# Two loads at the head of the load queue change places in an eight-core two-layer gated attention kernel

## The chip, the cores and the metric

The kernel runs on all 8 cores of one Trainium2 chip, four cores on each of two dies. Every core runs the same program on its own 256 of the 2048 rows, with no exchange between cores. The metric is the device time of the slowest core in microseconds (us), the median over several runs. The engines are TensorE (PE in the rows, its weight loads PEld), VectorE (DVE), ScalarE (ACT), GpSimd (POOL) and SyncE (SP), which here does nothing but ask for transfers.

## The reference, cut to what matters

Two layers, each a gated cross attention to a short context followed by a gated mixture of experts:

```python
x = x + tanh(g_xattn[0]) * L0_xattn(layernorm(x), ctx, ctx, mask_if1, ...)
x = x + tanh(g_ffn[0])   * L0_ffn(layernorm(x), ...)      # experts choose their tokens
x = x + tanh(g_xattn[1]) * L1_xattn(ctx, layernorm(x), mask_ik0, ...)
x = x + tanh(g_ffn[1])   * L1_ffn(layernorm(x), ...)      # tokens choose their experts
```

x is (4, 512, 128), the context (4, 32, 128), 16 heads. In the first feed-forward layer every expert takes the best 256 of all 2048 rows, so each core must know the router's probabilities of all rows. Therefore each core computes the first attention for all four batches, and only what comes after the experts' choice for its own 256 rows.

## The kernel before, in words

The order of work is written out by hand: one list of stages for each of TensorE, ScalarE, VectorE and GpSimd (`ORDER`, line 83), and one list of transfers for SyncE (lines 373 to 411). Each engine works through its list in order and waits on semaphores. The rows of the four batches (a core's own batch first) stand as 128 partitions by 4 tiles by 128 columns in `X`.

SyncE's list starts so: the first half of batch one's rows (two tiles, 128 KB, line 383), the first part of the weights (`EARLY`, 221 KB, line 377 through the helper `weights_part`), the second half of batch one's rows (128 KB, line 385, semaphore `x_rest_in`), the weights `QUERIES` (224 KB), a mask (32 or 64 KB by the shape of its rows), the rows of the second batch (`x[1]`, 256 KB, line 388), and then the other weights, transposed rows and expert matrices. No transfer in the list waits for anything until the output. All go out on one queue.

`EARLY` holds the gates, the identity, the columns of biases, the transposed context and the key weights. What waits for it first on each engine:
- VectorE: stage `SC` (line 1327, scales four bias columns), the first stage of its list. Behind it in order stand `LS:0:0` (`statistics`, line 1071: four statistics of batch one's four tiles, then four aggregates on line 1074; before the third of the four a wait for `x_rest_in`, line 1068), `C4` (a copy of the context), `K` (line 1340), `LA:0:0` (`normalise`, line 1095), and `LS:0:1`, the statistics of the second batch, which waits for `x[1]`.
- TensorE: stage `K:0:0` (line 655). Ahead of it in the list stand ten products on zeroes (`ID:0:10`, line 911), which give the engine something to do, and behind it six more (`ID:1:6`) and then the turning of batch one's normalised rows (`LN:0:0`, line 703).
- ScalarE: an exponential of the gates (line 462), and behind it the deviations of batch one (line 481).
- GpSimd: the centring matrix (line 433).

So the first statistics need only `X`, but stand on VectorE behind a stage that needs `EARLY`.

Of the kernel before, what the change touches and what calls it, by code (L numbers as in the profile page):

```python
# [16 lines left out]
TB = S // 128  # L17
# [183 lines left out]
def build(nc, x, x_t, mask_t0, mask_t1, weights, w_up, w_down, w_up1, w_dn1, out):  # L201
# [15 lines left out]
    with ExitStack() as ctx:  # L217
        def sb(name, shape, dt=F32):
            return ctx.enter_context(nc.sbuf_tensor(name, shape, dt))

        def sem(name):
            return ctx.enter_context(nc.semaphore(name))
# [15 lines left out]
        X, XBT = sb("X", [128, NT, D]), sb("XBT", [128, B * S])  # L238
# [77 lines left out]
        x_rest_in = sem("x_rest_in")  # L316
# [56 lines left out]
        @block.sync  # L373
        def _(sp):
            def weights_part(n):
                at = slice(W_PARTS[n], W_PARTS[n + 1])
                sp.dma_start(W[:, at], weights[:, at]).then_inc(w_in[n], 16)

            def raw_rows(b):
                sp.dma_start(XBT[:, S * b:S * b + S], x_t[b]).then_inc(xt_in[b], 16)  # L380

            half = TB // 2
            sp.dma_start(X[:, 0:half, :], x[0][:, 0:half, :]).then_inc(x_in[0], 16)
            weights_part(EARLY)
            sp.dma_start(X[:, half:TB, :], x[0][:, half:TB, :]).then_inc(x_rest_in, 16)
            weights_part(QUERIES)
            sp.dma_start(mask0[64:96, 0:S], mask_t0[0]).then_inc(mask_in[0], 16)
            sp.dma_start(X[:, TB:2 * TB, :], x[1]).then_inc(x_in[1], 16)
            weights_part(MASKING)
            weights_part(PROJECT)  # L390
            raw_rows(0)
            sp.dma_start(mask0[64:96, S:].rearrange("k (b s) -> k b s", b=B - 1), mask_t0[1:B].rearrange("b k s -> k b s"))\
                .then_inc(mask_in[1], 16)
            sp.dma_start(wup[:], w_up).then_inc(up_in, 16)
            weights_part(CHOICE)
            sp.dma_start(X[:, 2 * TB:3 * TB, :], x[2]).then_inc(x_in[2], 16)
            raw_rows(1)
            sp.dma_start(X[:, 3 * TB:4 * TB, :], x[3]).then_inc(x_in[3], 16)
            weights_part(LAYER1)
            raw_rows(2)  # L400
            raw_rows(3)
            sp.dma_start(mask1[64:96, :], mask_t1).then_inc(mask_in[2], 16)
            for k, (f0, fn) in enumerate(FCH):
                rows = fn + (k == NF - 1)
                sp.dma_start(wdn[0:rows, k, :, :], w_down[f0:f0 + rows]).then_inc(dn_in, 16)
            sp.dma_start(wdn1[:], w_dn1).then_inc(dn1_in, 16)
            sp.dma_start(wup1[:], w_up1).then_inc(up1_in, 16)
            for j in range(OT):
                sp.wait_ge(y_done[j], 1)
                sp.dma_start(out_dram[:, j, :], Y[:, j, :]).then_inc(y_out, 16)  # L410
            sp.wait_ge(y_out, 16 * OT)
# [1116 lines left out]
```

## Time and profile before

| what | us |
|---|---|
| median of the runs before | 110.25 (110.06 to 110.29, 3 runs) |
| the profiled execution, own time | 110.54 |
| span of its slowest core, core 4 | 108.8 |
| spans of its eight cores | 106.7 to 108.8 |

The span runs from a core's first to its last instruction; the 1.74 us between span and time lie around the program and hold no instruction. Times in the rows count from the start of the span. The landing time of a transfer is counted from the start of its issue on SyncE to the arrival of its last byte, and is printed to 0.1 us.

### The profile page before, as it was taken

What the parts mean: (1) busy time and instruction counts of PE and PEld (TensorE: products, weight loads), DVE (VectorE), ACT (ScalarE), POOL (GpSimd) and SP (SyncE); (2) the same over time, 40 slices, a digit from 0 to 9 for tenths busy, and PEclk for the clock granted to TensorE, in tenths of its full rate; (3) what the DMA queues carried; (4) which work ended last, traced back from release to release, by engine and by line L of the source; (5) the groups of instructions that cost most, each with busy time, mean ns of one, the idle gap of its engine ahead of it and who ended that gap; (6) DMA issues with size and microseconds to landing.
All of it is one profiled execution on the core that took longest, in us unless ns stands there. A gap on an engine that the chain in (4) does not pass through costs nothing.

```text
span 108.8 us, 1899 instructions; the slowest of 8 cores (106.7 to 108.8 us)
## 1 busy us (share of the span) xinstructions
PE 97.7 (90%) x617; PEld 63.9 (59%) x617; DVE 78.7 (72%) x286; ACT 62.0 (57%) x136; POOL 11.6 (11%) x20
## 2 busy tenths in 40 slices
PE   6997978799899999979999899999795899689991
PEld 2243633338326567543772698888692686378890
DVE  5199989999998899689878467479497701887331
ACT  4024547470899967589935996960256226583500
POOL 3010008995000000040000000000000000000000
PEclk9999999999999999999999999999999669999999
DMA  2999999998210000000000000000000000000001
GB/s 58 195 260 224 335 309 285 359 356 264 95 47 34 3 0 0 6 0 0 0 3 0 0 6 0 0 0 0 0 0 0 6 0 0 0 3 0 6 13 35
DMA packets 3473, 7.89 MB, mean 73 GB/s; under 512 B 402, under 2 KB 1330, under 8 KB 3464
## 3 DMA queue, kind: packets, MB, share of 16 engines
q1 hardware_dynamic: 3464, 7.78, 24.2%
q8 instruction: 5, 0.08, 0.3%
q14 instruction: 4, 0.03, 0.1%
HBM read 7.65 MB, written 0.13 MB: 72 GB/s over the span
## 4 chain that ended last, share of the span: by engine, by line
PE 56%; DVE 16%; ACT 4%; issue 3%; DVEq 0%
PE bank L898 10%; PE bank L886 4%; PE bank L965 4%; PE bank L940 3%; PE bank L761 3%; PE bank L805 3%; PE bank L785 3%; PE bank L808 3%; DVE XN L1095 3%; PE bank L724 3%; PE bank L791 2%; DVE stats L1071 2%; DVE acc L1269 2%; PE bank L746 2%; PE bank L725 2%
## 5 line engine op out<-in xcount | busy, mean ns | idle before, releaser
L1103 DVE TENSOR_REDUCE mx<-bank 128x16 f32<-128x512 f32 x18 | 11.9, 681 | 1.4 <-PE bank L725 1.3
L898 PE MATMUL bank<-wdn,MID 128*128 128x256 f32 (+1 forms) x48 | 11.2, 382 | 0.0
L898 PEld LDWEIGHTS bank<-wdn,MID 128*128 128x128 f32 (+1 forms) x48 | 8.9, 190 | 1.2
L469 ACT ACT_TABLE_LOAD x7 | 9.0, 1283 | 0.1
L538 ACT ACTIVATE PT<-bank 128x512 f32<-128x512 f32 x16 | 8.3, 602 | 0.9 <-PE bank L751 0.9
L1133 DVE TENSOR_TENSOR AT<-bank,AT 128x512 f32<-128x512 f32 (+1 forms) x6 | 3.3, 556 | 7.3 <-ACT AT L554 7.2
L724 PE MATMUL bank<-KR,QR 128*128 128x512 f32 x16 | 8.1, 524 | 0.0
L481 ACT ACTIVATE log_var<-mv,eps 128x4 f32<-128x4 f32 (+1 forms) x12 | 3.6, 297 | 7.7 <-DVE mv L1074 7.5
L911 PE MATMUL bank<-idle 128*128 128x512 bf16 x18 | 6.9, 542 | 1.1 <-POOL idle L415 1.1
L1196 DVE SCALAR_TENSOR_TENSOR beats<-PRW,P,W 128x256 bf16<-128x256 f32 x16 | 7.4, 526 | 0.0
L886 PE MATMUL bank<-XT,wup 128*128 128x256 f32 (+1 forms) x24 | 7.1, 390 | 0.0
L725 PE MATMUL bank<-W,shift 128*128 128x512 bf16 x18 | 7.0, 390 | 0.0
L805 PE MATMUL bank<-W,XBT 128*128 128x136 f32 x32 | 6.4, 280 | 0.4 <-ACT TAB L596 0.4
L703 PE MATMUL bank<-W,XN 128*128 128x128 f32 x22 | 4.7, 291 | 2.2 <-DVE XN L1095 2.1
L428 POOL TENSOR_SCALAR XBT<-XBT,bo_col 128x512 f32<-128x512 f32 x4 | 6.4, 1611 | 0.2 <-POOL bo_col L437 0.2
L524 ACT ACTIVATE shift<-bank 32x512 bf16<-32x512 bf16 (+1 forms) x6 | 2.8, 472 | 6.3 <-PE bank L734 6.3
L1071 DVE BATCH_NORM_STATS2 stats<-bank 128x6 f32<-128x128 f32 x20 | 5.0, 289 | 1.8 <-PE bank L808 1.7
L808 PE MATMUL bank<-W,AT 128*128 128x136 f32 x32 | 6.3, 279 | 0.0
L1224 DVE TENSOR_SCALAR_CACHE_REDUCE unread<-TAB,cuts 128x512 bf16<-128x512 f32 (+1 forms) x8 | 5.2, 673 | 1.4 <-ACT TAB L596 1.3
L703 PEld LDWEIGHTS bank<-W,XN 128*128 128x128 f32 x22 | 2.8, 140 | 5.6 <-issue 3.9
L1095 DVE TENSOR_SCALAR XN<-X,mv,rstd 128x128 f32<-128x128 f32 x18 | 5.6, 369 | 0.3 <-ACT rstd L482 0.2
L805 PEld LDWEIGHTS bank<-W,XBT 128*128 128x128 f32 x32 | 5.1, 190 | 1.0 <-issue 0.8
(181 smaller groups left out, 210.9 us busy)
## 6 DMA issues: line engine op xcount, KB each, us to landing
XBT<-in_x_t SPq DMA_DIRECT2D x4, 256.0 KB, 12.5
wdn<-in_w_down SPq DMA_DIRECT2D x2, 512.0 KB
X<-in_x SPq DMA_DIRECT2D x3, 256.0 KB, 11.7
wup<-in_w_up SPq DMA_DIRECT2D x1, 682.0 KB, 9.5
W<-in_weights SPq DMA_DIRECT2D x1, 620.5 KB, 11.7
wdn<-in_w_dn SPq DMA_DIRECT2D x1, 576.0 KB, 21.0
wup<-in_w_up SPq DMA_DIRECT2D x1, 576.0 KB, 17.3
W<-in_weights SPq DMA_DIRECT2D x1, 456.0 KB, 12.6
```

The costliest lines, as they stand in the source:

```text
L469: act.preload_act_table_set(name)
L538: act.activation(PT[:, b % 2, c, :], bank[k][:], ACT.Exp).then_inc(read_out[k], 1)
L703: ins = pe.transpose(bank[k][:, 128 * j:128 * j + 128], rows, ident)
L724: pe.matmul(bank[k][:], rows, KR[:, at, :], start=True, stop=False)
L725: fill(k)(pe.matmul(bank[k][:], masks, w16("mask_rows"), start=False, stop=True))
L805: pe.matmul(o, XBT[:, S * b + 128 * j:S * b + 128 * j + 128], w("ident", E0), start=True, stop=False)
L808: ins = pe.matmul(o, AT[:, b % 2, t], w("wo0", E0), start=False, stop=True)
L886: fill(k)(pe.matmul(bank[k][0:fn, 0:OWN], wup[:, g, f0:f0 + fn], XT1[:, 0, :], start=True, stop=True))
L898: ins = pe.matmul(bank[k][:, 2 * D * (g % 2):2 * D * (g % 2) + 2 * D], MID[0:rows_in, NF * g + f, 128 * j:128 * j + 128], wdn[0:rows_in, f ...
L1095: dve.tensor_scalar(out_rows, rows, mv[:, t, 0:1], rstd[:, t:t + 1], ALU.subtract, ALU.mult)\
L1103: dve.tensor_reduce(mx[:, at, :], bank[k][:].rearrange("p (h k) -> p h k", h=H), AX_X, ALU.max)\
L1196: dve.scalar_tensor_tensor(beats[:, e, j, :], PRW[:, e, :], P0[:, j, e:e + 1], ties[:, j, :], ALU.subtract, ALU.is_lt).then_inc(beats_done, 1)
```

## The change

The request for the second half of batch one's rows moves one place forward, ahead of the request for `EARLY`:

```diff
@@ -381,8 +381,8 @@
 
             half = TB // 2
             sp.dma_start(X[:, 0:half, :], x[0][:, 0:half, :]).then_inc(x_in[0], 16)
+            sp.dma_start(X[:, half:TB, :], x[0][:, half:TB, :]).then_inc(x_rest_in, 16)
             weights_part(EARLY)
-            sp.dma_start(X[:, half:TB, :], x[0][:, half:TB, :]).then_inc(x_rest_in, 16)
             weights_part(QUERIES)
```

No instruction of another engine changes or moves, no transfer changes its size, and from the fourth request on SyncE's list is as before.

## Rows read from the trace of the kernel before

**Rows 1.** The cores: span and mean granted clock of four of the eight.
```profile
core 1: 108.6 us, clock 0.984
...
core 4: 108.8 us, clock 0.984
...
core 6: 106.7 us, clock 1.000
core 7: 108.7 us, clock 0.984
```
**Rows 2.** Windows, VectorE, core 4: stretch, length, busy (instructions), clock, DMA share, GB/s.
```profile
8.60:20.00 11.40, 10.77 (x32) 1.00 0.98 297
```
**Rows 3.** Timeline, VectorE, core 4: start us, length us, engine, line, work, [idle before].
```profile
5.44 0.16 DVE L1327 TENSOR_TENSOR scaled<-W 128x4 f32<-128x4 f32 x1 [2.20 <-DMA W<-in_weights]
5.52 0.92 DVE L1071 BATCH_NORM_STATS2 stats<-X 128x6 f32<-128x128 f32 x4
...
8.62 0.86 DVE L1071 BATCH_NORM_STATS2 stats<-X 128x6 f32<-128x128 f32 x4
...
77.72 0.17 DVE L1256 TENSOR_TENSOR sel<-RT,bank 128x16 f32<-128x16 f32 x1 [1.25 <-PE bank L877]
```
**Rows 4.** Timeline, VectorE, core 1: second batch's statistics, and a late stage.
```profile
8.45 0.86 DVE L1071 BATCH_NORM_STATS2 stats<-X 128x6 f32<-128x128 f32 x4
...
77.32 0.17 DVE L1256 TENSOR_TENSOR sel<-RT,bank 128x16 f32<-128x16 f32 x1 [1.25 <-PE bank L877]
```
**Rows 5.** Timeline, VectorE, core 7: wait for EARLY, then for the second batch.
```profile
5.02 0.16 DVE L1327 TENSOR_TENSOR scaled<-W 128x4 f32<-128x4 f32 x1 [1.78 <-DMA W<-in_weights]
...
8.62 0.87 DVE L1071 BATCH_NORM_STATS2 stats<-X 128x6 f32<-128x128 f32 x4 [0.39 <-DMA X<-in_x]
```
**Rows 6.** Windows, all engines, cores 4 and 6: the stretch with the low clock.
```profile
84.00:88.00 4.00, 3.63 (x19) 2.83 (x19) 2.04 (x7) 0.71 (x3) 0.00 (x0) 0.66 0.01 4
...
84.00:88.00 4.00, 3.78 (x33) 3.05 (x33) 1.81 (x7) 1.29 (x4) 0.00 (x0) 1.00 0.01 4
```
**Rows 7.** Timeline, SyncE, core 4: the issues of EARLY, second half, second batch.
```profile
1.16 0.42 SPq L377 DMA_DIRECT2D W<-in_weights  x1
1.63 0.42 SPq L385 DMA_DIRECT2D X<-in_x  x1
...
3.05 0.42 SPq L388 DMA_DIRECT2D X<-in_x  x1
```
**Rows 8.** DMA issues and line 385, core 4: us to landing of EARLY, then second half.
```profile
W<-in_weights SPq DMA_DIRECT2D x1, 221.0 KB, 4.3
...
L385 SPq DMA_DIRECT2D X<-in_x x1: 424/424/424, 1.6 to 1.6; - x1
...
DMA to landing us min/median/max: 4.3/4.3/4.3
```
**Rows 9.** Core 0: VectorE's wait for EARLY (timeline); landing of line 385.
```profile
5.22 0.16 DVE L1327 TENSOR_TENSOR scaled<-W 128x4 f32<-128x4 f32 x1 [1.98 <-DMA W<-in_weights]
...
DMA to landing us min/median/max: 3.8/3.8/3.8
```
**Rows 10.** Windows, all engines, core 4: last three columns clock, DMA share, GB/s.
```profile
2.70:5.40 2.70, 2.70 (x7) 0.76 (x5) 0.54 (x1) 0.00 (x0) 0.00 (x0) 1.00 0.96 193
```
**Rows 11.** Line 388 (second batch's rows), core 7: us to landing.
```profile
DMA to landing us min/median/max: 5.6/5.6/5.6
```
**Rows 12.** Timeline, TensorE and its weight loads, core 4, early.
```profile
4.05 0.15 PEld L911 LDWEIGHTS bank<-idle 128*128 128x128 bf16 x1 [0.28 <-issue]
4.47 0.15 PEld L911 LDWEIGHTS bank<-idle 128*128 128x128 bf16 x1 [0.28 <-issue]
...
1.09 4.45 PE L911 MATMUL bank<-idle 128*128 128x512 bf16 x10 [1.09 <-POOL idle L415]
...
6.04 1.83 PE L911 MATMUL bank<-idle 128*128 128x512 bf16 x6
```
**Rows 13.** Timeline, VectorE, core 6: the second batch's statistics.
```profile
8.02 0.87 DVE L1071 BATCH_NORM_STATS2 stats<-X 128x6 f32<-128x128 f32 x4 [0.83 <-DMA X<-in_x]
```

## The prediction, made before the changed kernel was run

> **What bounds the kernel now.** The change touches the first transfers only, so I read the profile from the start: the cores side by side [rows 1], then VectorE's timeline, because VectorE opens the chain and is nearly full for a long time after it: 10.77 of 11.40 us busy up to 20 us [rows 2]. The reader should see one wait there. VectorE's list begins with a stage that needs EARLY; on core 4 it starts at 5.44 us after 2.20 us idle on the weights [rows 3]. Everything behind it follows without a gap that a transfer ends: batch one's statistics at 5.52, the second batch's statistics at 8.62 us [rows 3].
>
> How much does that start matter 108 us later? The eight cores answer, since they start at different times. The mark I use is the start of the second batch's statistics. On core 4 it is 8.62 us and the span 108.8, a difference of 100.2; on core 1 it is 8.45 us and the span 108.6, again 100.2 [rows 1, 3, 4]; on core 7 it is 8.62 and 108.7, a difference of 100.1 [rows 1, 5]. A core that starts later ends later by as much. At a late stage the distance is still fixed to 0.2 us: 77.72 less 8.62 is 69.10 on core 4, 77.32 less 8.45 is 68.87 on core 1 [rows 3, 4]. Between the two I find no transfer that VectorE waits for on any core. So a delay of that mark goes into the time in full.
>
> Cores 0 and 6 leave the line, core 6 with a span of 106.7 [rows 1]: they do not have the stretch of lower TensorE clock between 84 and 88 us (mean 0.66 on core 4, 1.00 on core 6) [rows 6]. Six of the eight cores have that stretch.
>
> **The change, part by part.** SyncE issues the same instructions, each about 0.42 us. EARLY, now second at 1.16 us, becomes third and is issued at 1.63; the second half of the rows takes its place at 1.16 [rows 7]. From the fourth request on neither the moment of issue nor the bytes ahead change, so QUERIES, the mask, the second batch's rows and all that follow cost nothing here: what stands in front of them is the same 477 KB.
>
> *The gain.* The third statistic of batch one waits for the second half. On core 4 the four statistics take 0.92 us, those of the second batch, whose data lie ready, 0.86 [rows 3]. The gain is 0.06 us at most; on six of the other cores the four take 0.86 to 0.87 and on core 3 0.88, so there it is nothing. The second half arriving earlier than that is worth nothing, because the statistics stand behind the stage that needs EARLY.
>
> *The loss.* EARLY now lands behind 128 KB more. The trace of before does not show that landing, but it shows a near relative: the second half, which today is issued at 1.63 us, behind the same first half and the same EARLY. Its landing closes 477 KB; EARLY's landing will close the same 477 KB from the same moment of issue. On core 4 it lands 4.3 us after 1.63, at 5.93 [rows 7, 8], EARLY at 1.16 plus 4.3, which VectorE sees at 5.44 [rows 3]. The slip is 0.49 us. On core 0 it is 1.63 plus 3.8, or 5.43, less 5.22: 0.21 us [rows 9]. The eight cores lie between these two, with a mean of 0.33. A wider bound from above is the rate: 128 KB (131,072 bytes) at the 193 GB/s of that stretch is 0.68 us [rows 10]. Below, a gain is excluded, as EARLY is asked for later and behind more; the least is nothing. I take what the second half shows core by core, since it is the same bytes on the same queue, and keep 0 and 0.68 for the range.
>
> A rule speaks against taking the order of landing from the order of asking. The Trainium skill, "DMA: Bandwidth & Descriptors", section "Queues, rings and completion order", says that the data descriptors on a ring carry no barrier, so that a later one may finish first and completion is not in order for an issuing engine. By it EARLY might overtake and the slip be nothing. Here, on all eight cores, first half, EARLY and second half land in the order of asking, so the sum goes by the rows and the other case stands among the rivals.
>
> *What moves with EARLY.* SC, statistics, copy, keys and normalisation on VectorE move together. ScalarE's exponential of the gates, GpSimd's centring matrix and TensorE's K:0:0 move too, but ScalarE's next work waits for VectorE's aggregates and GpSimd's next for VectorE's tanh, so they cost nothing of their own. On TensorE the ten idle products end at 5.54 us (1.09 plus 4.45) [rows 12], so a hole of up to 0.4 us opens before K:0:0 on core 4; the six idle products behind it keep their distance to the rows they precede.
>
> *The sum on the profiled execution.* Core 4: 0.49 less 0.06, or 0.43 us, from 110.54 to 110.97. Core 1: slip 0.31, and its shorter distance (68.87) may become core 4's (69.10), so 0.3 to 0.5 more on 108.6. Core 7 gains cover: there the second batch's rows, not EARLY, set the mark (0.39 us of waiting) [rows 5]. VectorE's work from EARLY to the mark takes 3.12 us (8.62 less 5.44, less the 0.06) [rows 3], so EARLY alone would allow 8.14 on core 7 now and 8.45 with a slip of 0.31, still under 8.62: core 7 stays. The profiled execution lies 0.29 us over the median and its core 4 has the latest EARLY of the eight, so the median execution will see a little less than 0.43. With core 4's 0.43, the mean slip of 0.33 and core 1's 0.3 to 0.5 I take 0.40: 110.25 plus 0.40 is 110.65. A measurement of this kernel can tell about 0.2% (0.22 us) from no change.
>
> **The rivals.**
>
> *A. The second batch's rows set the pace (not slower).* On the core that ends last the mark may be set by line 388 and not by EARLY. Core 7 shows it: those rows land 5.6 us after 3.05, at 8.65, where EARLY alone would allow 8.14 [rows 5, 7, 11]. That transfer keeps its place and its landing. It decides where it lands later than EARLY's new landing plus the 3.12 us of VectorE's work; then the slip is absorbed, about 0 to 0.1 us remains, and the time is 110.25 to 110.35. Against it: only cores 3, 6 and 7 wait there, and of these core 3 would lose 0.2 of its 0.41. Chance 0.16.
>
> *B. EARLY lands no later.* Not the bytes ahead set its landing but a latency that the first transfers share, or it overtakes the rows asked for before it. The slip is nothing, the 0.06 is gained, the time 110.2. For it: EARLY reaches VectorE 3.9 us after its request on core 7 and 4.3 on core 4 [rows 3, 5, 7], so something other than bytes counts too. Chance 0.08.
>
> *C. TensorE stays at its lower clock (slower still).* The idle products of core 4 load weights at 4.05 and 4.47 us, 0.42 us apart for 512 columns [rows 12]: that is 1.2 GHz, the lower of its two levels, although the column of the granted clock prints 1.00 [rows 10]. The six after K:0:0 take 1.83 us together [rows 12], where six at 0.427 would take 2.56, so the clock rises among them. If the hole before K:0:0 puts that off, the six end 0.73 us later and the turning of batch one's rows waits for them. I count on no cover behind it, so about 0.7 more arrives: 110.65 plus 0.7 is 111.4. The Trainium skill, "TensorE: Matmul & The Clock Gate", section "What's actually happening", says that the low rate is the default and activity lifts it; by this a hole at that moment is harmful. Against it: the hole is short beside 4.4 us of products before it. Chance 0.08.
>
> *D. The low clock near 85 us goes (faster).* Cores that have it all end about 1.5 us later for the same mark: 100.2 against 106.7 less 8.02, or 98.7, on core 6 [rows 1, 13]. Were the new alignment to spare all slow cores, the time would be 110.65 less 1.5, about 109.2. One spared core gains nothing, as the slowest of eight counts. Chance 0.04.
>
> **How the numbers follow.** Forecast 0.64, A 0.16, B 0.08, C 0.08, D 0.04. The forecast alone spans a slip of 0.21 to 0.68, or 110.4 to 110.95. The range takes in A and B below and part of C above: 110.2 to 111.1. Faster by over 0.2%: D, and a third of B when its 0.06 meets a lucky 0.2 us between the two late distances, 0.07. Same: A, the rest of B and 0.01 of the forecast's low end, 0.22. Slower: the rest of the forecast and C, 0.71.
>
> **What would show it.** Right: SyncE's second issue is line 384's rows and EARLY's is at 1.63 us; VectorE's first stage starts 0.2 to 0.5 us later on each core; the four statistics of batch one take 0.86 everywhere; the second batch's statistics start later by the same, except where they wait for their own rows, as on cores 3, 6 and 7; the distance from there to the end stays 100.1 to 100.2 us on cores with the low clock. Wrong: EARLY landing before 5.2 us on the cores that end last; a VectorE wait for line 388 on the slowest core; idle products 0.43 us apart behind K:0:0; or a mean clock of 1.00 on all eight cores.

## The result, and the profile after

The changed kernel took 111.56 us (median of 22 runs, 110.51 to 113.1) against 110.42 for the kernel before beside it (22 runs). The ratio is 1.0066, 95% interval 1.0042 to 1.0090: slower by 0.73 us (0.0066 times 110.42), where 0.40 was forecast. Only runs in the quicker of the chip's two states enter a ratio, so nine of these 22 (111.72 to 113.10 us, each with a core whose mean granted clock is 0.968 or 0.969) are left out of it, and the medians over all runs lie further apart, by 1.14 us. The direction held. The size did not, and the median of 111.56 lies above the stated range of 110.2 to 111.1.

The profiled execution, 110.51 us, was the quickest of the 22, so its span tells less than its marks. The cores after, span and mean granted clock, beside [rows 1]:

```profile
core 2: 108.3 us, clock 1.000
core 3: 108.7 us, clock 0.984
core 4: 108.7 us, clock 1.000
...
core 7: 107.4 us, clock 1.000
```

Only core 3 has the stretch of low clock between 84 and 88 us here, against six cores in [rows 1, 6]. The windows of cores 3 and 4 show it in the third last column:

```profile
84.00:88.00 4.00, 3.63 (x20) 2.95 (x20) 2.04 (x7) 0.57 (x3) 0.00 (x0) 0.68 0.02 4
...
84.00:88.00 4.00, 3.11 (x17) 2.15 (x19) 3.00 (x11) 1.46 (x7) 0.00 (x0) 1.00 0.02 4
```

Core 4 thus ends at 108.7, a tenth earlier than before, with its start almost a microsecond later. VectorE's timeline on core 4 after, beside [rows 3]:

```profile
6.35 0.16 DVE L1327 TENSOR_TENSOR scaled<-W 128x4 f32<-128x4 f32 x1 [3.11 <-DMA W<-in_weights]
6.43 0.87 DVE L1071 BATCH_NORM_STATS2 stats<-X 128x6 f32<-128x128 f32 x4
...
9.48 0.86 DVE L1071 BATCH_NORM_STATS2 stats<-X 128x6 f32<-128x128 f32 x4
...
13.95 0.69 DVE L1103 TENSOR_REDUCE mx<-bank 128x16 f32<-128x512 f32 x1 [0.41 <-PE bank L725]
...
79.03 0.17 DVE L1256 TENSOR_TENSOR sel<-RT,bank 128x16 f32<-128x16 f32 x1 [1.25 <-PE bank L877]
```

The first stage starts at 6.35 in place of 5.44, the mark at 9.48 in place of 8.62. From the mark to the late stage it is 69.55 us (79.03 less 9.48), before 69.10: 0.45 more, with a new wait for TensorE of 0.41 at 13.95. On core 2 it is 69.42, on the other six 69.05 to 69.08. SyncE's issues on core 4, beside [rows 7]:

```profile
0.72 0.38 SPq L383 DMA_DIRECT2D X<-in_x  x1
1.16 0.42 SPq L384 DMA_DIRECT2D X<-in_x  x1
1.63 0.90 SPq L377 DMA_DIRECT2D W<-in_weights  x2
...
3.06 0.42 SPq L388 DMA_DIRECT2D X<-in_x  x1
```

And us from issue to landing on core 4, EARLY (221 KB) and the second half, beside [rows 8]:

```profile
W<-in_weights SPq DMA_DIRECT2D x1, 221.0 KB, 4.7
...
DMA to landing us min/median/max: 2.5/2.5/2.5
```

EARLY lands at 6.3 (1.63 plus 4.7). The second half lands at 3.7 (1.16 plus 2.5), in place of 5.9. Nothing but its place against EARLY had changed, so much of its 4.3 us before had been time spent behind EARLY.

TensorE and its weight loads on core 4, beside [rows 12]:

```profile
7.39 0.15 PEld L911 LDWEIGHTS bank<-idle 128*128 128x128 bf16 x1 [0.28 <-issue]
7.82 0.15 PEld L911 LDWEIGHTS bank<-idle 128*128 128x128 bf16 x1 [0.28 <-issue]
...
1.09 4.45 PE L911 MATMUL bank<-idle 128*128 128x512 bf16 x10 [1.09 <-POOL idle L415]
6.37 0.79 PE L655 MATMUL bank<-W 128*128 128x128 f32 x2 [0.84 <-DMA W<-in_weights]
6.96 2.77 PE L911 MATMUL bank<-idle 128*128 128x512 bf16 x6
9.52 1.06 PE L703 MATMUL bank<-W,XN 128*128 128x128 f32 x4
```

There is a hole of 0.84 us before K:0:0, and the six idle products behind it stand 0.43 apart and take 2.77 us in place of 1.83. The lower clock, 1.2 GHz, lasts through all six.

Core 7, whose cover the prediction had counted (VectorE's timeline, beside [rows 5]):

```profile
5.49 0.17 DVE L1327 TENSOR_TENSOR scaled<-W 128x4 f32<-128x4 f32 x1 [2.25 <-DMA W<-in_weights]
...
8.62 0.86 DVE L1071 BATCH_NORM_STATS2 stats<-X 128x6 f32<-128x128 f32 x4
```

The mark stays at 8.62, and the wait of 0.39 is used up. No core waits for the second batch's rows any more.

### The profile page after: what moved, and what is told of

Read it like the earlier page. It is cut to its first block, busy times and chain, and to the rows that moved or that the text cites. A ratio compares the mean times of both kernels' runs of the same rounds, so it can differ in the third digit from the quotient of the medians.

```text
span 108.7 us, 1899 instructions; the slowest of 8 cores (107.4 to 108.7 us)
## 1 busy us (share of the span) xinstructions
PE 97.7 (90%) x617; PEld 64.0 (59%) x617; DVE 78.7 (72%) x286; ACT 62.0 (57%) x136; POOL 11.7 (11%) x20
## 4 chain that ended last, share of the span: by engine, by line
PE 56%; DVE 16%; ACT 4%; issue 3%; DVEq 0%
PE bank L898 10%; PE bank L886 4%; PE bank L965 4%; PE bank L940 3%; PE bank L761 3%; PE bank L805 3%; PE bank L785 3%; PE bank L808 3%; PE bank L724 3%; DVE XN L1095 2%; PE bank L791 2%; DVE stats L1071 2%; DVE acc L1269 2%; PE bank L746 2%; PE bank L725 2%
```

## The experiments

VectorE's first stage is used as the moment at which EARLY is seen. The table gives its mean over the eight cores, the mean from EARLY's request to it, and the latest mark of the eight, each from the one profiled execution of that kernel; the ratio to the kernel before comes from the runs of both, as above. Place is EARLY's place in its queue.

| kernel | place, request at us | EARLY seen | from its request | latest mark | ratio (95%) |
|---|---|---|---|---|---|
| before | 2, 1.16 | 5.03 | 3.87 | 8.62 | 1 |
| changed | 3, 1.63 | 5.79 | 4.16 | 9.48 | 1.0066 (1.0042 to 1.0090) |
| e1 weights first | 1, 0.72 | 3.94 | 3.22 | 8.65 | 0.9987 (0.9955 to 1.0019) |
| e2 one request | 2, 1.16 | 4.63 | 3.47 | 8.91 | 0.9979 (0.9949 to 1.0009) |
| e3 small ahead | 3, 1.62 | 5.33 | 3.70 | 9.13 | 1.0057 (1.0031 to 1.0082) |
| e4 hole filled | 3, 1.63 | 5.34 | 3.71 | 9.43 | 1.0062 (1.0035 to 1.0088) |
| e5 changed again | 3, 1.63 | 5.58 | 3.95 | 9.24 | 1.0077 (1.0031 to 1.0123) |
| e6 one request, old places | 2, 1.16 | 4.49 | 3.33 | 9.25 | 0.9980 (0.9949 to 1.0012) |
| e7 before with a hole | 2, 1.16 | 4.97 | 3.81 | 8.38 | 1.0006 (0.9974 to 1.0037) |
| e8 weights, rows | 1, 0.72 | 4.12 | 3.40 | 8.35 | 1.0024 (0.9982 to 1.0067) |
| e9 on ScalarE | 1, 0.72 | 4.56 | 3.84 | 8.19 | 0.9975 (0.9945 to 1.0004) |
| e10 one request, later | 2, 1.63 | 4.97 | 3.34 | 8.62 | 1.0018 (0.9983 to 1.0052) |
| e11 three ahead | 4, 2.10 | 6.15 | 4.05 | 9.76 | 1.0143 (1.0104 to 1.0181) |
| e12 halves by partition | 3, 1.95 | 6.05 | 4.11 | 9.71 | 1.0125 (1.0073 to 1.0176) |
| e13 the same, order of before | 2, 1.33 | 4.72 | 3.39 | 9.18 | 1.0033 (1.0004 to 1.0062) |
| e14 two queues | 1, 0.72 | 5.75 | 5.03 | 9.94 | 1.0092 (1.0060 to 1.0124) |

**e1, EARLY ahead of both halves.**

```diff
-            sp.dma_start(X[:, 0:half, :], x[0][:, 0:half, :]).then_inc(x_in[0], 16)
             weights_part(EARLY)
+            sp.dma_start(X[:, 0:half, :], x[0][:, 0:half, :]).then_inc(x_in[0], 16)
```

> The request for EARLY goes to the very head of the list, ahead of both halves of batch one's rows. Theory T1 (EARLY lands a nearly fixed 4 us after its own request: 3.9 us is the mean of the eight cores before, 4.1 after): VectorE's first stage starts at 0.72 plus 3.9, about 4.6 us, 0.4 earlier than before's mean of 5.02. Theory T2 (the bytes ahead set it): 128 KB fewer ahead, between 0.33 and 0.77 earlier, 4.3 to 4.7. Both: the second half still lands by about 5.3 to 5.9, and the second batch's rows at 8.0 to 8.6, so on most cores the mark (start of the second batch's statistics) is now set by one of those transfers and stays at 8.0 to 8.6: about 0.1 to 0.3 us faster than before at best, ratio 0.997 to 1.000.

EARLY came 1.09 us sooner than before, and sooner than both theories had it (4.3 us at the least), but the time did not follow. VectorE's timeline on core 5 shows who is late next:

```profile
3.98 0.17 DVE L1327 TENSOR_TENSOR scaled<-W 128x4 f32<-128x4 f32 x1 [0.74 <-DMA W<-in_weights]
4.60 0.89 DVE L1071 BATCH_NORM_STATS2 stats<-X 128x6 f32<-128x128 f32 x4 [0.45 <-DMA X<-in_x]
...
8.48 0.87 DVE L1071 BATCH_NORM_STATS2 stats<-X 128x6 f32<-128x128 f32 x4 [0.72 <-DMA X<-in_x]
```

The second batch's rows set the mark on seven of the eight cores (waits of 0.22 to 0.92). An earlier EARLY is worth little, a later one counts in full: the kernel before stands near that corner.

**e2, batch one's rows in one request ahead of EARLY** (256 KB, the same bytes ahead as in the changed kernel, in one request fewer).

```diff
-            half = TB // 2
-            sp.dma_start(X[:, 0:half, :], x[0][:, 0:half, :]).then_inc(x_in[0], 16)
+            sp.dma_start(X[:, 0:TB, :], x[0]).then_inc(x_in[0], 16)
             weights_part(EARLY)
-            sp.dma_start(X[:, half:TB, :], x[0][:, half:TB, :]).then_inc(x_rest_in, 16)
```

> Batch one's rows in one request of 256 KB ahead of EARLY, so EARLY is issued at 1.16 us as before, but behind as many bytes as in the changed kernel. T1 (own request sets it): EARLY reaches VectorE at 5.0 us as before (mean of eight cores), ratio 1.000. T2 (bytes ahead set it): at 5.35 to 5.8, 0.3 to 0.8 us later than before, ratio 1.003 to 1.007. The requests behind it go out 0.47 us sooner than in either kernel, which gains nothing where EARLY sets the pace.

With twice the bytes ahead EARLY came 0.40 us sooner than before, not later, so T1's fixed time from the request (5.0) missed too. The bytes ahead do not make the slip. The later requests moved one place forward too, which e6 takes out.

**e3, an unused load of 8 KB between the first half and EARLY** (order of before otherwise; it moves bytes that nobody reads).

```diff
             sp.dma_start(X[:, 0:half, :], x[0][:, 0:half, :]).then_inc(x_in[0], 16)
+            sp.dma_start(small_load[:], x[0][0:16, 0, :]).then_inc(small_in, 16)
             weights_part(EARLY)
```

> A load of 8 KB that nobody uses stands between the first half of the rows and EARLY: EARLY is issued one place later (about 1.63 us), as in the changed kernel, but behind only 8 KB more. T1: EARLY reaches VectorE 0.47 us later than before, at 5.5 (mean), time 0.4 to 0.7 us longer, ratio 1.004 to 1.007. T2: at 5.0 to 5.1, ratio 0.999 to 1.002. All later requests go out 0.47 us later as well.

One small request ahead put EARLY 0.30 us later than before, between the two theories, and the ratio at 1.0057, about that of the changed kernel with 128 KB. The case is not clean: the later requests slid by one place as well, and three cores waited for the second batch's rows.

**e4, the changed kernel with twelve idle products ahead of K:0:0 and four behind**, for rival C.

```diff
-        ID:0:10 K:0:0 ID:1:6 ...
+        ID:0:12 K:0:0 ID:1:4 ...
```

> The changed kernel with two of the six idle products moved ahead of K:0:0 (12 and 4 in place of 10 and 6). Theory T3 (the hole ahead of K:0:0 keeps TensorE at the lower clock on some cores, cores 2 and 4 in the profiled run, and costs these about 0.4 us behind the mark): no core shows its idle products behind K:0:0 0.43 us apart, the distance from the mark to the first gate stage is 69.1 us on all cores, and the time is 0.3 to 0.5 us under the changed kernel's, ratio to before about 1.003. If the hole is harmless: the same as the changed kernel, ratio 1.0066, with cores still at 69.4 to 69.5.

TensorE's timeline on core 4:

```profile
1.08 5.30 PE L911 MATMUL bank<-idle 128*128 128x512 bf16 x12 [1.08 <-POOL idle L415]
6.18 0.53 PE L655 MATMUL bank<-W 128*128 128x128 f32 x2
6.55 1.03 PE L911 MATMUL bank<-idle 128*128 128x512 bf16 x4
```

Four products in 1.03 us are at the higher clock, and the distance from mark to late stage is 69.05 to 69.22 on all cores. Yet the ratio is 1.0062. So the hole is real on single cores, but it is not what makes the kernel slower.

**e5, the changed kernel itself**, beside e6 to e8, unedited.

> The changed kernel once more, beside the next three on one chip, as their measure. T1 (place in the list sets EARLY's landing): EARLY reaches VectorE at 5.3 to 5.9 us (mean of eight cores), ratio to before 1.004 to 1.009. T3 (hole): on some cores the six products behind K:0:0 stand 0.43 us apart.

The slip stands at 0.55 us, the ratio at 1.0077. Its slowest core, core 3 (109.0 us), shows an event of another kind. TensorE's windows (the granted clock is third from the end):

```profile
9.00:11.00 2.00, 1.26 (x4) 0.67 (x4) 1.97 (x11) 1.10 (x3) 0.00 (x0) 0.94 1.00 284
11.00:14.00 3.00, 3.00 (x12) 2.19 (x10) 1.94 (x6) 1.27 (x2) 0.00 (x0) 0.50 1.02 300
14.00:15.00 1.00, 1.00 (x8) 0.54 (x6) 0.77 (x2) 0.00 (x0) 0.00 (x0) 0.91 0.93 297
```

and TensorE's timeline before it:

```profile
1.08 3.72 PE L911 MATMUL bank<-idle 128*128 128x512 bf16 x10 [1.08 <-POOL idle L415]
5.84 0.49 PE L655 MATMUL bank<-W 128*128 128x128 f32 x2 [1.03 <-DMA W<-in_weights]
6.17 1.46 PE L911 MATMUL bank<-idle 128*128 128x512 bf16 x6
```

The granted clock falls to 0.50 for three microseconds, and the distance to the late stage is 70.39, or 1.3 more than elsewhere. The section on the hardware comes back to it.

**e6, one request as in e2, with the unused 8 KB load third**, so that everything from QUERIES on is asked for as before.

```diff
-            half = TB // 2
-            sp.dma_start(X[:, 0:half, :], x[0][:, 0:half, :]).then_inc(x_in[0], 16)
+            sp.dma_start(X[:, 0:TB, :], x[0]).then_inc(x_in[0], 16)
             weights_part(EARLY)
-            sp.dma_start(X[:, half:TB, :], x[0][:, half:TB, :]).then_inc(x_rest_in, 16)
+            sp.dma_start(small_load[:], x[0][0:16, 0, :]).then_inc(small_in, 16)
             weights_part(QUERIES)
```

> Batch one's rows in one request of 256 KB, EARLY second at 1.16 us, a load of 8 KB that nobody uses third, and from the fourth request on everything in the places of before and of the changed kernel. EARLY has the same bytes ahead as in the changed kernel, but the place of before. T1 (place): EARLY reaches VectorE at 4.6 to 5.0 us (mean), ratio 0.997 to 1.002. T2 (bytes): at 5.3 to 5.8, ratio 1.003 to 1.008.

EARLY at 4.49 with 256 KB ahead confirms e2 without its side effect. All eight cores now wait 0.31 to 1.30 us for the second batch's rows, so the 0.54 us gained at EARLY show no gain that the interval can tell.

**e7, the kernel before with eight idle products ahead of K:0:0**, which opens a hole without moving EARLY.

```diff
-        ID:0:10 K:0:0 ID:1:6 ...
+        ID:0:8 K:0:0 ID:1:6 ...
```

> The kernel before with eight idle products ahead of K:0:0 in place of ten, so TensorE's first products end about 0.85 us sooner and a hole like that of the changed kernel (0.4 to 0.9 us) opens while EARLY keeps its place. T3 (hole): some cores show the six products behind K:0:0 0.43 us apart and a distance from the mark to the gate stage of 69.4 to 69.6 us; time up to 0.4 us longer, ratio 1.002 to 1.004. If the hole is harmless: ratio 0.999 to 1.001 and all distances at 68.9 to 69.2.

Holes of 0.17 to 0.84 us stand on six cores, and the time does not change (1.0006); the distances are 68.83 to 69.28. On no core did the lower clock last through all six products here (they take 1.46 to 2.28 us), so it is e4, where no hole is left and the ratio stays, that answers rival C: the hole explains nothing of the 0.66% that could be measured.

**e8, EARLY first, then batch one whole, then the second batch, then QUERIES** (and eight idle products).

```diff
-            half = TB // 2
-            sp.dma_start(X[:, 0:half, :], x[0][:, 0:half, :]).then_inc(x_in[0], 16)
             weights_part(EARLY)
-            sp.dma_start(X[:, half:TB, :], x[0][:, half:TB, :]).then_inc(x_rest_in, 16)
+            sp.dma_start(X[:, 0:TB, :], x[0]).then_inc(x_in[0], 16)
+            sp.dma_start(X[:, TB:2 * TB, :], x[1]).then_inc(x_in[1], 16)
             weights_part(QUERIES)
             sp.dma_start(mask0[64:96, 0:S], mask_t0[0]).then_inc(mask_in[0], 16)
-            sp.dma_start(X[:, TB:2 * TB, :], x[1]).then_inc(x_in[1], 16)
```

> A version after T1: EARLY first, batch one's rows in one request second, the second batch's rows third, then QUERIES, the mask and the rest; eight idle products ahead of K:0:0. T1: EARLY reaches VectorE at about 3.9 us, the second batch's rows land by about 6 to 6.5, so the mark moves from 8.4 (mean before) to about 7.2, and the time falls by up to 1 us, ratio 0.991 to 0.996. T2 (bytes): EARLY at 4.3 to 4.7, mark at 7.5 to 7.9, ratio 0.994 to 0.998. If the QUERIES weights or the mask then come too late, VectorE or TensorE waits for them near 9 to 11 us and the gain is smaller.

The marks came earliest so far (7.27 to 8.35), but no gain can be told, where both theories forecast one. On core 4 TensorE waited 1.24 and 1.13 us for the next weights, and its distance to the late stage grew to 70.67.

**e9, EARLY on ScalarE's queue**, ahead of its first table load; SyncE's later requests move one place forward.

```diff
+            act.dma_start(W[:, early], weights[:, early]).then_inc(w_in[EARLY], 16)
             act.preload_act_table_set("natural_log_exp_and_others")
...
             sp.dma_start(X[:, 0:half, :], x[0][:, 0:half, :]).then_inc(x_in[0], 16)
-            weights_part(EARLY)
```

> The kernel before, with EARLY asked for by ScalarE (its own queue, ahead of its first table load, at about 0.72 us) and no longer by SyncE, so every later request of SyncE stands one place earlier. Theory (EARLY's landing follows the moment and the place of its own request): VectorE's first stage starts 3.8 to 4.3 us on the mean of the cores, as in the run with EARLY first on SyncE (3.94), against 5.03 before; the second batch's rows then set the mark on most cores, as they did there, but are asked for 0.47 us earlier, so the mark is 0.3 us earlier than before on the mean; ratio 0.994 to 0.999. Rival (the bytes that all queues share set it): 256 KB of rows and 224 KB of QUERIES run beside EARLY from the first moment, so VectorE's first stage starts at 5.0 us or later and the ratio is 1.000 or above.

4.56 lies between the two: later than first place on SyncE's queue (3.94), earlier than before (5.03). Whether that is what SyncE's queue moves beside it, or the other queue itself, this run does not part. The mean mark is 7.96 against 8.38; the interval of the ratio just includes 1.

**e10, one request, and EARLY held back to the changed kernel's moment.**

```diff
-            half = TB // 2
-            sp.dma_start(X[:, 0:half, :], x[0][:, 0:half, :]).then_inc(x_in[0], 16)
+            sp.dma_start(X[:, 0:TB, :], x[0]).then_inc(x_in[0], 16)
+            sp.wait_ge(moment_come, 1)
             weights_part(EARLY)
-            sp.dma_start(X[:, half:TB, :], x[0][:, half:TB, :]).then_inc(x_rest_in, 16)
...
             pool.memset(p1[:], -1.0).then_inc(gate_const, 1)
+            pool.memset(delay[:], 0).then_inc(moment_come, 1)
```

> Batch one's rows in one 256 KB request, then SyncE waits for a clearing on GpSimd that ends at about 1.6 us, then EARLY and the rest: EARLY is asked for at the changed kernel's moment (1.63 us) and behind the same 256 KB, but as second request and not as third. If the moment alone counts: VectorE's first stage at 5.4 to 5.8 us on the mean and a ratio of 1.005 to 1.008, like the changed kernel (5.57 over its three runs). If each request ahead costs by itself, beside its issue: one request with EARLY at 1.16 us had 4.49 to 4.63, so 0.47 us later gives 4.95 to 5.10 and a ratio of 0.999 to 1.003.

SyncE and VectorE on core 7:

```profile
0.72 0.38 SPq L383 DMA_DIRECT2D X<-in_x  x1
1.63 0.81 SPq L378 DMA_DIRECT2D W<-in_weights  x2
```

```profile
5.03 0.16 DVE L1326 TENSOR_TENSOR scaled<-W 128x4 f32<-128x4 f32 x1 [1.79 <-DMA W<-in_weights]
...
8.21 0.87 DVE L1070 BATCH_NORM_STATS2 stats<-X 128x6 f32<-128x128 f32 x4
```

This is the run that decides most. Against e2 and e6 the moment is 0.47 later and EARLY 0.34 to 0.48 later: a later request arrives later by about as much. Against the changed kernel the moment (1.63) and the bytes ahead (256 KB) are the same and one request is missing: EARLY comes at 4.97 in place of 5.79, 5.58 and, with the hole filled, 5.34 (mean 5.57). The rows in two requests cost about 0.6 us beside the issue (0.4 to 0.8, by the execution that e10's single one is set beside). That is not a price of EARLY's place: in the order of before one request stands ahead of EARLY, as in e10, and EARLY took 3.87 us from its request where e10 has 3.34. The ratio (1.0018) can't be told from 1.

**e11, the second half as two requests of 64 KB**, both ahead of EARLY.

```diff
-            sp.dma_start(X[:, half:TB, :], x[0][:, half:TB, :]).then_inc(x_rest_in, 16)
+            for j in range(half, TB):
+                sp.dma_start(X[:, j:j + 1, :], x[0][:, j:j + 1, :]).then_inc(x_rest_in, 16)
             weights_part(EARLY)
```

> The changed kernel with the second half of batch one's rows asked for in two requests of 64 KB, so EARLY is fourth, at about 2.10 us, behind the same 256 KB; every later request is 0.47 us later too. Theory (landing follows the place of the request): the first stage of VectorE 0.5 to 1.0 us later than in the changed kernel, 6.1 to 6.6 us on the mean of the cores, and a ratio of 1.009 to 1.015. Rival (bytes ahead): the same 256 KB, so 5.6 to 5.8 us as in the changed kernel and a ratio of 1.005 to 1.008.

EARLY at 6.15, 0.58 later than the mean of the changed order, with not a byte more ahead, and the ratio is about twice as far from 1 (1.0143); in that profiled execution the distance from mark to late stage was longer on five cores too (69.22 to 70.43). The theory of the place holds and the rival of the bytes falls. Counted from its own request EARLY took 4.05 us, against 3.94 on the mean of the changed order, so what the third request cost was mainly the time of its issue.

**e12 and e13, two halves of 64 rows of 2 KB**, in the changed order and in that of before. Since the halves are cut by partitions, batch one's statistics wait for both.

```diff
-            sp.dma_start(X[:, 0:half, :], x[0][:, 0:half, :]).then_inc(x_in[0], 16)
-            sp.dma_start(X[:, half:TB, :], x[0][:, half:TB, :]).then_inc(x_rest_in, 16)
+            sp.dma_start(X[0:64, 0:TB, :], x[0][0:64]).then_inc(x_in[0], 16)
+            sp.dma_start(X[64:128, 0:TB, :], x[0][64:128]).then_inc(x_in[0], 16)
             weights_part(EARLY)
```

> The changed kernel with batch one's rows split by partitions and not by tiles: two requests of 128 KB ahead of EARLY as before, in the same places and at the same moments, but of 64 rows of 2 KB each in place of 128 of 1 KB, so the packets ahead are 128 of 2 KB, as in the single request, and not 256 of 1 KB. If the number of requests ahead counts: VectorE's first stage at 5.4 to 5.8 us on the mean of the cores as in the changed kernel (5.57 over its three runs), ratio 1.005 to 1.008. If the number or size of the packets counts: as in the single request asked for at the same moment (4.97), so 4.8 to 5.1 us and a ratio of 0.998 to 1.003.

> The kernel before with the same split by partitions: first half, EARLY, second half, each half 64 rows of 2 KB. If requests count: VectorE's first stage at 4.9 to 5.1 us on the mean, as before (5.03 and 4.97), ratio 0.998 to 1.002. If packets count: 4.4 to 4.7 us, as with the single request at the same moment (4.49 and 4.63), and a ratio of 0.996 to 0.999. In both the statistics of batch one need both halves from their start and may wait up to 0.4 us for the second on some cores.

SyncE on core 2 of e12:

```profile
0.72 0.55 SPq L381 DMA_DIRECT2D X<-in_x  x1
1.33 0.57 SPq L382 DMA_DIRECT2D X<-in_x  x1
1.96 1.05 SPq L376 DMA_DIRECT2D W<-in_weights  x2
```

A request of 64 rows takes 0.55 us to issue, not 0.4, so EARLY was asked for at 1.95 and not, as expected, at 1.63. Even counted from its own request it took 4.11, not the 3.34 of e10: 2 KB rows did not help in this order. In the order of before the same halves gave 3.39, below the 3.87 of rows of 1 KB, so there they did. Neither the number of requests nor the length of the rows explains both orders. By these runs the second request ahead costs 0.72 in this form and about 0.1 in that of the changed kernel; the two forms don't agree on a price. e13's ratio missed both expectations: the second half made batch one's statistics late on seven cores (waits of 0.19 to 1.12), and on six cores it was the second batch's rows, asked for half a microsecond later than before, that set the mark (waits of 0.41 to 0.61).

**e14, EARLY and QUERIES on ScalarE's queue, one request for batch one, the second batch third on SyncE's**: what the runs so far pointed to as better than both kernels.

```diff
+            for n in (EARLY, QUERIES):
+                at = slice(W_PARTS[n], W_PARTS[n + 1])
+                act.dma_start(W[:, at], weights[:, at]).then_inc(w_in[n], 16)
             act.preload_act_table_set("natural_log_exp_and_others")
...
-            half = TB // 2
-            sp.dma_start(X[:, 0:half, :], x[0][:, 0:half, :]).then_inc(x_in[0], 16)
-            weights_part(EARLY)
-            sp.dma_start(X[:, half:TB, :], x[0][:, half:TB, :]).then_inc(x_rest_in, 16)
-            weights_part(QUERIES)
+            sp.dma_start(X[:, 0:TB, :], x[0]).then_inc(x_in[0], 16)
```

> The kernel before with EARLY and QUERIES asked for by ScalarE (0.72 and 1.14 us, ahead of its first table load, which then starts at about 1.6 us) and batch one's rows in one request of SyncE, so the second batch's rows are asked for at about 1.63 us in place of 3.05. Theory (requests ahead on the same queue and the moment count): EARLY as in the run with EARLY on ScalarE (4.56) or a little sooner, VectorE's first stage at 4.2 to 4.6 us on the mean of the cores, no wait for the second batch's rows, the mark 3.12 us later at 7.3 to 7.8 us against 8.38 before, and a ratio of 0.990 to 0.996. Rival (the bytes share the engines whatever their order): what comes forward pushes EARLY or QUERIES back, TensorE waits for QUERIES or MASKING, and the ratio is 0.997 or above.

The theory fell. VectorE on core 3:

```profile
6.44 0.16 DVE L1323 TENSOR_TENSOR scaled<-W 128x4 f32<-128x4 f32 x1 [3.20 <-DMA W<-in_weights]
...
9.57 0.86 DVE L1067 BATCH_NORM_STATS2 stats<-X 128x6 f32<-128x128 f32 x4
```

First on its queue and asked for at 0.72, EARLY came at 4.87 to 6.81, on four cores later than 6.2. Against e9, QUERIES stands right behind EARLY on the same queue and rows are brought forward on SyncE's. That these transfers took EARLY's share of the engines is likely, but it is not shown, nor which of them did. A place at the head of its queue did not protect EARLY here.

## Why the prediction was wrong

**The views and the mark: right.** A later start went through: the distance from the mark to the late stage stayed at 69.05 to 69.08 us on six cores, and on core 3, which has the low clock, span less mark is 100.2 (108.7 less 8.53).

**The gain: right, and nothing.** Batch one's statistics take 0.86 to 0.87 on every core.

**The loss: the step that failed.** The prediction put EARLY's new landing at that of the second half, since both close 477 KB from a request at 1.63 us. That gave EARLY 3.7 us from its request on the mean, less than the 3.87 it took before. It took 4.16, 3.95 and 3.71 in the three profiled executions of that order, a mean of 3.94: it kept its time, and so came later by the 0.47 us of the request and 0.1 more. The mean slip is 0.57 (5.57 less the 5.00 of before and e7) where 0.33 was forecast; between the two first executions core 4 slipped by 0.91 for 0.49, core 0 by 0.71 for 0.21. The upper bound of 0.68, by the rate, was no bound on single cores either. Nor can one trace give the slip core by core: core 4 saw EARLY at 6.35, 5.24 and 5.89 us in the three executions of the changed order. The proxy was a smaller transfer whose time depended on its place: behind EARLY the second half took 2.7 to 4.3 us from its request, ahead of EARLY it takes 2.2 to 3.1.

Nor is "477 KB in front" what is moved by then. The windows of core 4 from the first request to 0.1 us ahead of VectorE's first stage, before and after, GB/s in the last column:

```profile
0.72:5.34 4.62, 4.25 (x10) 1.34 (x10) 1.97 (x3) 1.28 (x1) 0.64 (x6) 1.00 0.67 143
```

```profile
0.72:6.25 5.53, 4.45 (x10) 1.34 (x10) 1.96 (x3) 1.28 (x1) 0.64 (x6) 1.00 0.68 153
```

Before, 4.62 us at 143 GB/s are 661 kB, where what was asked for up to EARLY is 357 kB (349 KB). After, 5.53 at 153 are 846 kB, where it is 488 kB. So 300 to 360 kB of requests that stand behind EARLY had moved before it was complete. The Trainium skill, "DMA: Bandwidth & Descriptors", section "Two DMAs through the same engine are not ordered", says that descriptors of one queue on one engine start in order but are pipelined, and that nothing orders transfers across the 16 engines; these sums agree.

Between 2.70 and 5.40 us, the window of [rows 10], core 4 moved 166 GB/s in place of 193:

```profile
2.70:5.40 2.70, 2.70 (x7) 0.76 (x5) 0.54 (x1) 0.00 (x0) 0.00 (x0) 1.00 0.86 166
```

Over the eight cores it is 168 after, 202 before, at the same mean busy share of the engines (0.95 and 0.93). The mean is 187 and 214 in e10 and e2, with one request for the rows, and 144 in e11 with three ahead. The Trainium skill, the same page, section "Why a DMA increments its semaphore by 16 and not by 1", gives, in its column for previous generations, 2 KiB per partition over 128 partitions as the least transfer that saturates the DMAs; a half brings 1 KB, the whole 2 KB, and the 187 of e10 against 168 agrees with it. The 4.11 us of e12 show that the length of the rows is not all of it. What makes the rows dear in two requests stays open.

**From the slip to the time: mis-sized by its own rule.** The prediction thought that a median execution sees less than core 4. The slowest of eight cores counts, and the latest mark moved from 8.62 and 8.38 (before, e7) to 9.48, 9.43 and 9.24 (changed, e4, e5), or by 0.88 on the mean; the mean mark moved by 0.47 (8.27 to 8.74). The 0.73 us lie between. The lists of all runs, which give every core's span and mean clock, bear it out: cores with a mean clock of 1.00 have a mean span of 107.64 us in the 32 runs of the changed order (e5's among them) and of 107.04 in 116 runs of the kernel before, 0.60 more.

**A term that the sum left out.** The early fall of the clock seen in e5 was no part of the forecast. Of the 22 runs the 12 without a core at a mean clock of 0.968 or 0.969 have a median of 110.95 us, inside the stated range; the ten with such a core have 112.2. The last section tells what is known of it; its cause stays open.

**What moved and what did not: right in part.** From the fourth request on the moments of issue stayed, and the second batch's rows landed 4.5 to 5.5 us after their request (4.5 to 5.6 before). Core 7's mark stayed at 8.62, but by luck: the prediction had the second batch's rows hold it there, with EARLY allowing 8.45. Those rows came 0.5 us sooner this time, in 5.1 us (line 388, core 7):

```profile
DMA to landing us min/median/max: 5.1/5.1/5.1
```

EARLY came later than forecast, and 5.49 plus the 3.12 of work is 8.61. The hole before K:0:0 was 0.84 on core 4, not up to 0.4, as the slip was larger.

**The rivals.** A did not come: no core waits for the second batch's rows. B did not come: EARLY was later on all eight. C came in part, 0.45 us on core 4 and 0.56 on core 2 (69.42 against 68.86 before) where the price was 0.7, and filling the hole (e4) bought nothing that could be measured. D did not come: this execution has one core with a mean clock below 0.99, e5 has three and e4 four, and in all 22 runs the longest span is that of a core with 0.985 or less (in the profiled one together with core 4).

## What to carry to other kernels

A transfer's landing isn't to be borrowed from its neighbour in the list: a small transfer behind a big one lands late because of it, and says nothing of what the big one does when they change places. Count from each transfer's own request, and take a place in the list as at least the issue of the request ahead. If two loads must both stand ahead of the one that opens the chain, ask for them in one request: here 256 KB in one cost the time nothing that could be told (e2, e6, e10), in two 0.7 us. And look at all runs, not only at the profiled one: here the profiled execution was the quickest of the 22.

## What the runs showed of the hardware

TensorE's clock can fall well after a hole. On core 3 of e5, core 0 of e10, core 1 of e11 and cores 6 and 7 of e12 the granted clock was about 0.50 from 11 to 14 us, and the distance from the mark to the late stage 70.26 to 70.43 in place of 69.05: 1.2 to 1.4 us. What they share: the ten idle products took 3.64 to 3.90 us, not 4.45, so they had reached the higher clock early, and then stood 0.60 to 1.7 us before K:0:0. It is not enough: core 3 of e14, with 3.68 and a wait of 1.70, kept 1.00 from 9 to 15 us. It was seen on five cores of the 32 in those four executions, and on none in the other twelve, the first ones of before and of the changed kernel among them.

It comes more often in the changed order. Core 0 of e10 and core 7 of e12, the two traced cores with a mean clock of 0.968 or 0.969, have both low stretches, at 11 to 14 us and at 84 to 88 us. A core with such a mean stands in 15 of the 32 runs of the changed order and in 10 of the 118 runs of the kernel before that list their clocks (on the chip of e5, in 5 of 10 and 1 of 32); among the runs that enter the ratios it is 5 of 22 and 5 of 91. In e11 and e12, where EARLY came latest, it is 9 of 12 runs, in e1 and e2 none of 25. A late EARLY alone does not settle it: it is 1 of 6 in e14 (EARLY at 5.75), 3 of 12 in e6 (4.49) and 3 of 12 in e4, which has no hole. What makes the clock fall there stays open.
